# Attention loop: small steps of positions, placing, routing, statistics and scatters spread anew over the eight slots of an iteration

### What is the reference?

```python
x = x + 0.5 * _L0_ffn_ref(_layernorm(x), ...)     # phase 1: attention + experts
x = x + _L0_attn_ref(_layernorm(x), ...)          # retention, between the phases
x = x + 0.5 * _L0_ffn_ref(_layernorm(x), ...)     # phase 2: attention + experts

def _L0_ffn_ref(src, ...):
    q = (src @ Wq + bq).reshape(B, T, 16, 8)      # k and v alike
    ...
    probs = jax.nn.softmax(scores, axis=-1)
    attn = jnp.einsum('bhqk,bkhd->bqhd', probs, v).reshape(B, T, D_MODEL)
    attn = attn @ Wo + bo
    x = _layer_norm(src + attn, ln1_g, ln1_b)
    keys = (x @ router_w + router_b)[..., 0]
    expert_idx = jnp.remainder(jnp.floor(keys).astype(jnp.int32), N_EXPERTS)
    ...                                           # one of four experts for each token
    return _layer_norm(x + ff_out, ln2_g, ln2_b)
```

### What was edited?

Steps move to other slots; two copies of ScalarE become one; the order of GpSimd's list changes.

- VectorE, steady state: the statistics of `i + 2` go from slot 2 to slot 0 and their aggregations from slot 5 to slot 4; routing from slots 0, 1 and 2 to slots 1, 2 and 4; the second tile's statistics of `i - 2` from slot 3 to slot 4 and their aggregations from slot 4 to slot 6; the three placing steps from slots 4 and 5 to slot 6.
- TensorE: the position matmuls go from slot 4 to slot 6.
- ScalarE: the copies of expanded q and k become one of 512 columns; the copy of v goes from slot 0 to slot 1.
- GpSimd: scatters are one iteration later (`i - 4`) and stand ahead of the preparation of `i + 2`, which now stands ahead of the layer norm of `i - 2`; each of the two scatters waits for a burst's end.
- The early expert table starts two slots later.

```diff
--- before.py
+++ after.py
@@ -210,6 +210,7 @@
         qk_lo = sb("qk_lo", [P, 2, SEQ], FP32R)
         stacks = sb("stacks", [P, 2 * GROUPS * SEQ], FP32R)
         q_st, k_st = (stacks[:, n * GROUPS * SEQ:(n + 1) * GROUPS * SEQ].rearrange("p (g t) -> p g t", g=GROUPS) for n in range(2))
+        both_st = stacks[:].rearrange("p (n g t) -> p n g t", n=2, g=GROUPS)
         q2_st = sb("q2_st", [P, GROUPS, SEQ], FP32R)
         mx = sb("mx", [P, 2, TT, P], FP32R)
         probs = sb("probs", [P, RING, TT, SEQ])
@@ -577,7 +578,7 @@
 
                 if g == 0:
                     pe.wait_ge(lo_ready, b * 2 + 2)
-                o = take("caac"[g], ex_ready, b * 8 + 2 * g + 2)
+                o = take("caac"[g], ex_ready, b * GROUPS + g + 1)
                 for n in range(2):
                     half = o[:, n * SEQ:(n + 1) * SEQ]
                     pe.matmul(half, sel_r[:, g, 2 * n, :], qk_hi[:, n, :], start=True, stop=False)
@@ -600,7 +601,7 @@
 
                 if first:
                     if h % GH == 0:
-                        pe.wait_ge(ex_ready, b * 8 + 2 * (h // GH) + 2)
+                        pe.wait_ge(ex_ready, b * GROUPS + h // GH + 1)
                     wait(pe, max_done, b * (NH // 2) + h // 2)
                 if second:
                     if h2 % GH == 0:
@@ -786,6 +787,8 @@
                         turn["b"] = (att_ready, i - 1)
                     if live(i - 1, base):
                         turn["a"], turn["c"] = (q2_ready, (i - 1) * 4 + 2), (q2_ready, (i - 1) * 4 + 3)
+                    if live(i - 4, base):
+                        turn["a"] = (pos_ready, (i - 4) * 3 + 1)
                     for p in part:
                         bs, hs = (i, 2 * p - 10) if p >= 5 else (i - 1, 2 * p + 6)
                         if isinstance(i, int) and i == BATCH == base:
@@ -797,6 +800,8 @@
                         if live(i, base) or live(bs, base):
                             score_burst(i, 2 * p, bs, hs, live(i, base), live(bs, base), p if drained(i, base) else None)
                         if p == 0:
+                            if sees_tiles(i - 4, base):
+                                pe.wait_ge(early_ready, base // BATCH * EARLY_STEPS + 1)
                             if live(i, base):
                                 expand(i, 1)
                                 project_v(i)
@@ -823,16 +828,14 @@
                                 expand(i, 3)
                             if live(i - 1, base):
                                 weigh_values(i - 1, 2)
-                            if live(i - 3, base):
-                                position(i - 3, base)
                         elif p == 5:
-                            if sees_tiles(i - 3, base):
-                                pe.wait_ge(early_ready, base // BATCH * EARLY_STEPS + 1)
                             if live(i - 1, base):
                                 weigh_values(i - 1, 3)
                             if live(i, base):
                                 spread_max(i, 1)
                         elif p == 6:
+                            if live(i - 3, base):
+                                position(i - 3, base)
                             if live(i + 1, base):
                                 expand(i + 1, 0)
                             if live(i - 1, base):
@@ -1044,8 +1047,7 @@
                 act.wait_ge(ex_ps, b * 4 + g + 1)
                 wait(act, prob_ps, (b - 1) * (NH // 2) + 2 * g + 2)
                 o = (bank_c, bank_a, bank_a, bank_c)[g]
-                act.activation(q_st[:, g, :], o[:, 0:SEQ], ACT.Copy).then_inc(ex_ready, 1)
-                act.activation(k_st[:, g, :], o[:, SEQ:2 * SEQ], ACT.Identity, bias=ones_col[:]).then_inc(ex_ready, 1)
+                act.activation(both_st[:, :, g, :], o.rearrange("p (n t) -> p n t", n=2), ACT.Identity, bias=ones_col[:]).then_inc(ex_ready, 1)
 
             def shift_q(b, g):
 
@@ -1137,9 +1139,10 @@
                             exp(bs, hs, p if drained(i, base) else None)
                         if p == 0 and live(i, base):
                             out_expand(i, 1)
-                            out_v(i)
                         if p == 0 and live(i - 2, base):
                             out_attT(i - 2, base)
+                        if p == 1 and live(i, base):
+                            out_v(i)
                         if p == 1 and live(i - 1, base):
                             out_pv(i - 1, 0)
                             shift_q(i - 1, 3)
@@ -1323,10 +1326,10 @@
             wv_heads = wqkv[:, 256:512].rearrange("p (h v) -> p h v", h=RH)
             LATER_PARTS = 14
 
-            def layer_norm(b, which, src, dst):
+            def layer_norm(b, which, src, dst, tiles=range(TT)):
 
                 s, done = ln_scratch[which], ln_sem[which]
-                for t in range(TT):
+                for t in tiles:
                     dve.bn_stats(s["six"][:, t, :], src(t)).then_inc(done, 1)
 
             def layer_norm_moments(b, which):
@@ -1444,8 +1447,10 @@
                     step = dve.tensor_tensor(counts[:], counts[:], masks[:], ALU.add)
                 step.then_inc(pos_ready, 1)
 
-            EARLY_AT = {(14, 4): (0,), (14, 5): (1, 2), (14, 6): (3, 4), (14, 7): (5, 6), (15, 0): (7,), (15, 1): (8, 9),
-                        (15, 2): (10,), (15, 3): (11,), (15, 4): (12, 13), (15, 5): (14,), (15, 6): (15,), (15, 7): (16,)}
+            STEADY_ROUTE = ((), (0, 1, 2), (3, 4, 5, 6), (), (7,), (), (), ())
+            DRAINED_ROUTE = ((0, 1, 2), (3, 4), (5, 6, 7), (), (), (), (), ())
+            EARLY_AT = {(14, 6): (0, 1), (14, 7): (2, 3), (15, 0): (4, 5), (15, 1): (6, 7), (15, 2): (8, 9), (15, 3): (10, 11),
+                        (15, 4): (12, 13), (15, 5): (14,), (15, 6): (15,), (15, 7): (16,)}
 
             def early_table(ph, n):
 
@@ -1601,24 +1606,16 @@
                     def x_tile(t):
                         return xs[:, at(i + 2, base), t, :]
                     for p in part:
-                        if p == 4 and live(i - 2, base):
+                        if p == (6 if live(i, base) else 4) and live(i - 2, base):
                             dve.wait_ge(ln1, (i - 2) * 8 + 2)
-                        if p == (3 if ahead(i, base) else 5) and live(i + 2, base):
+                        if p == (3 if ahead(i, base) else 4) and live(i + 2, base):
                             dve.wait_ge(prep_ln, (i + 2) * 8 + 2)
                         if live(i, base):
                             maximum(i, 2 * p)
-                        if p == 0:
-                            if live(i - 3, base):
-                                for n in range(0 if is_last(i - 3, base) else 1, 3):
-                                    route(i - 3, base, n)
-                        elif p == 1:
-                            if live(i - 3, base):
-                                route(i - 3, base, 3)
-                                route(i - 3, base, 4)
-                        elif p == 2:
-                            if live(i - 3, base):
-                                for n in range(5, 8):
-                                    route(i - 3, base, n)
+                        for n in (STEADY_ROUTE if live(i, base) else DRAINED_ROUTE)[p]:
+                            if live(i - 3, base) and (n or is_last(i - 3, base)):
+                                route(i - 3, base, n)
+                        if p == (2 if ahead(i, base) else 0):
                             if live(i + 2, base):
                                 if isinstance(i, int) and i == 0:
                                     dve.wait_ge(ld_xs, 16)
@@ -1626,29 +1623,31 @@
                                     dve.wait_ge(ld_xr, 16)
                                 wait(dve, prep_ln, (i + 2) * 8)
                                 layer_norm(i + 2, "prep", x_tile, None)
-                        elif p == 3:
+                        if p == 3:
                             if live(i + 2, base) and ahead(i, base):
                                 layer_norm_moments(i + 2, "prep")
                             if live(i - 2, base):
                                 add_attention(i - 2, base)
                             if live(i - 2, base):
-                                layer_norm(i - 2, "ln1", lambda t: y1[:, t, :], None)
+                                layer_norm(i - 2, "ln1", lambda t: y1[:, t, :], None, range(1) if live(i, base) else range(TT))
                         elif p == 4:
-                            if live(i - 2, base):
+                            if live(i - 2, base) and live(i, base):
+                                layer_norm(i - 2, "ln1", lambda t: y1[:, t, :], None, range(1, TT))
+                            elif live(i - 2, base):
                                 layer_norm_moments(i - 2, "ln1")
                             if is_last(i - 2, base):
                                 last_scale(i - 2)
-                            if live(i - 3, base):
```

(38 more changed lines are left out.)

### What does the profiler show before the change?

The page is one execution under the profiler, slowest core; times in us unless marked ns, Lnnn a source line. Parts: engine busy times, 40 slices in busy tenths (PEclk is TensorE's granted clock), DMA queues, the critical chain, the costliest instruction groups (busy, mean ns, idle before and its releaser), DMA issues.

```text
span 926.4 us, 26219 instructions
## 1 busy us (share of the span) xinstructions
PE 808.8 (87%) x8479; PEld 605.9 (65%) x8479; DVE 743.4 (80%) x1841; ACT 656.2 (71%) x1370; POOL 540.2 (58%) x866
## 2 busy tenths in 40 slices
PE   4989989999998789579999988999889988888894
PEld 3656656666665689557878766666666666657894
DVE  4688888888887778659898876788888888877985
ACT  2578888888877578534545555988888888884884
POOL 4126566466473666726777773365665665646666
PEclk9999999999999999879999998999999999998997
DMA  9995699000004569230000000000000000046781
GB/s 275 376 418 123 146 414 400 18 11 23 12 18 132 152 200 286 83 92 1 1 0 0 0 2 1 1 13 13 12 23 11 14 20 11 21 139 185 215 260 51
DMA packets 41814, 96.65 MB, mean 104 GB/s; under 512 B 5224, under 2 KB 25470, under 8 KB 37260
## 3 DMA queue, kind: packets, MB, share of 16 engines
q1 hardware_dynamic: 36236, 83.11, 27.7%
q0 software_dynamic: 5504, 12.63, 3.8%
HBM read 43.64 MB, written 53.13 MB: 104 GB/s over the span
## 4 chain that ended last, share of the span: by engine, by line
PE 46%; DVE 20%; issue 18%; POOL 9%; ACT 3%; DMA 2%; DVEq 1%; SPq 0%; POOLq 0%; ACTq 0%
DVE mx L1371 11%; PE duo L590 10%; PE duo L647 8%; DVE qk_lo L1360 3%; PE duo L583 3%; PE duo L584 2%; PE duo L897 2%; POOL x_mid L1960 2%; PE duo L876 2%; POOL out L1960 2%; PE duo L628 2%; PE duo L885 2%; PE duo L855 2%; PE duo L858 1%; PE duo L934 1%
## 5 line engine op out<-in xcount | busy, mean ns | idle before, releaser
L1371 DVE TENSOR_REDUCE mx<-duo 128x4 fp32r<-128x1024 f32 x256 | 312.3, 1220 | 78.1 <-PE duo L590 68.3
L1062 ACT ACTIVATE probs<-duo 128x1024 f32<-128x1024 f32 x256 | 262.9, 1028 | 59.1 <-PE duo L596 53.4
L590 PE MATMUL duo<-stacks 32*128 32x256 f32 x1024 | 132.5, 335 | 50.6 <-DVE mx L1371 38.3
L647 PE MATMUL duo<-probs,v_st 128*32 128x256 f32 x2048 | 141.8, 396 | 0.2
L590 PEld LDWEIGHTS duo<-stacks 32*128 32x128 f32 x1024 | 80.8, 190 | 88.8 <-issue 46.0
L596 PE MATMUL duo<-q_st,stacks 32*128 32x256 f32 x1024 | 131.1, 334 | 0.1
L1843 POOL TENSOR_TENSOR a_ln<-mv_ln,eps_ln 128x2 f32<-128x2 f32 x32 | 6.2, 195 | 161.3 <-DVE mv_ln L1336 161.2
L583 PE MATMUL duo<-qk_hi,sel_r 128*128 128x256 f32 x256 | 81.3, 339 | 8.6 <-DVE qk_lo L1360 8.6
L739 PE MATMUL duo<-w,xs 128*128 x608 | 78.6, 285 | 4.4 <-issue 2.2
L647 PEld LDWEIGHTS duo<-probs,v_st 128*32 128x32 f32 x2048 | 54.5, 111 | 41.8 <-issue 4.4
L596 PEld LDWEIGHTS duo<-q_st,stacks 32*128 32x128 f32 x1024 | 77.8, 187 | 1.4 <-ACT probs L1062 0.5
(11 more groups left out here) (223 smaller groups left out, 2073.8 us busy)
## 6 DMA issues: line engine op xcount, KB each, us to landing
x_sorted<-ret SPq DMA_DIRECT2D x2, 17476.0 KB, 53.0
wbuf<-w_pack SPq DMA_DIRECT2D x38, 512.0 KB
ret<-x_sorted SPq DMA_DIRECT2D x22, 257.0 KB
stacks<-x_sorted SPq DMA_DIRECT2D x12, 257.0 KB
wside<-w_pack SPq DMA_DIRECT2D x38, 66.0 KB
w_pack<-wbuf SPq DMA_DIRECT2D x2, 1024.0 KB, 8.0
decay_rows<-prow SPq DMA_DIRECT2D x1, 1536.0 KB
xs<-x_sorted SPq DMA_DIRECT2D x4, 257.0 KB
```

Source lines behind the costliest of these rows:

```text
L590: return pe.matmul(score_bank[h % 2][:, t * SEQ:(t + 1) * SEQ], q_st[r:r + 32, g, t * P:(t + 1) * P], k_st[r:r + 32, g, :], start=True, st ...
L647: last = pe.matmul(into[32 * j:32 * j + 32, :], v_st[:, half, t, first:first + VC], probs[:, (g * GH + j) % RING, t, :], start=(t == 0 and ...
L1062: act.activation(probs[:, h % RING:h % RING + 2, :, :], duo_now[:].rearrange("p (n t q) -> p n t q", n=2, t=TT), ACT.Exp, scale=SCALE).the ...
L1371: dve.tensor_reduce(rows, score_duo[:].rearrange("p (n t k) -> p n t k", n=2, t=TT), AX.X, ALU.max, negate=True).then_inc(max_done, 1)
```

### What were the times without the change?

| what | value |
|---|---|
| median time, 3 runs | 917.77 us |
| the profiled execution, its time and its span | 928.22 us, 926.4 us |
| busy, share of the span: TensorE, VectorE, ScalarE, GpSimd | 87%, 80%, 71%, 58% |
| the same for 150 to 275 us, in the first attention phase | 113.17, 107.10, 105.04, 77.38 us of 125 |
| maxima (256 of them, 128 a phase) | 312.3 us busy, 1220 ns each |
| exponentials (256) | 262.9 us busy, 1028 ns each |
| VectorE idle before a maximum for a burst, whole span | 68.3 us |
| TensorE idle before a burst for a maximum, whole span | 38.3 us |

### What did the forecast say?

The prediction took the round trip of burst, maximum and next burst to bound the attention phases. Its terms netted 0.75 us an iteration, taken as 0.45, over some 26 iterations: 12 us less, 906 us, range 898 to 916 us.

### What happened to the run time?

The kernel now needs 2.4% less time.

The changed kernel takes 0.9764 of the time of the one before (95% interval 0.9729 to 0.9799). On the 917.77 us of before that is 896.1 us (0.9764 x 917.77), some 21.7 us less. The ratio leaves out disturbed executions; those that are left of the changed kernel lie between 894.6 and 904.9 us.

The account below looks back on a forecast made before the run.

Parts of the forecast that it names:

- The bound: Attention phases: burst, maximum, next burst bind; about 1.95 us bare against 2.12 us a slot, 1.4 us an iteration reachable.
- Slot 6's maximum: Placing and an aggregation leave from before this maximum, which started 1.02 us after its burst instead of 0.55: 0.45 us gained.
- Slot 3: VectorE's statistics leave from before this slot's maximum, where TensorE idled 0.38 us before the next burst: 0.2 us gained.
- The slot after it: Slot after slot 3: half of slot 3's later statistics leave it, then TensorE's own list bounds: 0.15 us gained.
- The placing in slot 6: About 0.8 us of VectorE aggregation and placing in a gap of 0.65 us: 0.15 us lost, in slot 7.
- The joined copy: Spares ScalarE part of 385 ns four times an iteration, of which about 0.1 us is on the path.
- The deduction: Net gain an iteration cut from 0.75 us to 0.45 us, because TensorE and ScalarE stand close behind in most slots.
- The number of iterations, 26: Some 26 iterations of the two attention phases were taken as steady, for 12 us less in all.
- GpSimd's order "has slack and gives nothing itself": GpSimd's new list order was claimed to have slack and to give no gain by itself.
- The way to the other side: Last rows reach expert tiles late at each phase's end; slot 7's maximum slips over 0.3 us every iteration: 923 us.

### Why was the prediction right on the direction and too small on the size?

The main cause of the 2.4% is that small steps of VectorE no longer stand ahead of the maximum that the next burst waits for. Moved alone on the kernel before, the placing with its position matmuls and one aggregation gave a ratio of 0.9821 (0.9735 to 0.9906) and took 0.66 us from an iteration of 17.07 us, without a change to the instructions of ScalarE or GpSimd or their order. The whole change took 1.23 us, to 15.84. The other half goes with the statistics of the layer norms: with them in their new slots and routing, placing and position matmuls back in the old ones, the maxima after slots 2 and 3 follow in 1.89 and 1.98 us, where the kernel before has 2.17 and 2.27. This half was not moved alone on the kernel before, so its size is not measured cleanly. A smaller part is TensorE's: from the burst of slot 4 to that of slot 5 the changed kernel takes 2.11 us, and 2.29 with the position matmuls back in slot 4, right ahead of the burst.

- **The bound.** The prediction said that the phases are bound by the round trip of burst, maximum, burst. This held: the busy time of TensorE, VectorE and ScalarE changed by less than 1% each, and the slots went from 2.12 to 2.01 us. Of the 1.4 us between the iteration before and eight bare round trips, which the prediction called reachable, 1.23 were reached.
- **Slot 6's maximum.** Its start after the burst was to lose 0.45 us; the step from slot 5's maximum to it lost 0.39 (2.41 to 2.02). The size was near, the reason only in part: with placing and routing put back in the changed kernel this step is 2.08 us, so some 0.33 of the 0.39 are the aggregation and a sum of counts that GpSimd had slowed from 0.16 to 0.33 us.
- **Slot 3.** The statistics ahead of its maximum were to give 0.2 us; the step from slot 2's maximum to it lost 0.16 (2.172 to 2.016).
- **The slot after it.** It was to give 0.15 us, since TensorE's own list would then bound. The step gave 0.29 (2.27 to 1.98). TensorE's list was taken for longer than it is: from slot 3's burst to slot 4's it is 1.95 us in the changed kernel against 2.26 before.
- **The placing in slot 6.** It was to cost 0.15 us, as 0.8 us of work in a gap of 0.65. The work took 0.68 us (212.38 to 213.06) and ended 0.07 us before the maximum could start. The step from slot 6's maximum to slot 7's got shorter, 1.97 to 1.87.
- **The joined copy.** It was to give 0.1 us. With two copies put back in the changed kernel the iteration took 15.78 us, no longer than with one: it gives nothing.
- **What was not in the sum.** The step from slot 1's maximum to slot 2's fell by 0.22 us (2.186 to 1.962). In the kernel before it was 2.40 to 2.52 us in 7 of the 18 iterations read and 2.00 to 2.13 in the others. In the seven, ScalarE's copy of the expansion in slot 0 started 0.43 to 0.52 us after the exponential ahead of it had ended, and the next exponential was late by as much. One of them, with the idle time before it in brackets:

```profile
126.08 0.38 ACT L1047 ACTIVATE stacks<-duo 128x256 fp32r<-128x256 f32 x1 [0.52 <-PE duo L584]
```

In the changed kernel, and with only placing and aggregation moved, no iteration has this. What sets it off was not isolated; in both, ScalarE's first copy of an expansion has no semaphore signal of its own any more. The one trace of the kernel before is of an execution of 928.22 us, 8.7 us above the median, so it is not shown that all of the 0.22 us come from the change.
- **The step that failed.** "Net 0.75 us; I take 0.45 us, because TensorE and ScalarE stand close behind in most slots." The deduction was the main error: the neighbours did not hold the bursts, six of eight of which follow in 1.92 to 1.98 us in the changed kernel, and the iteration lost 1.23 us. Beyond the deduction the sum itself was 0.48 us short, mostly by the three terms above: slot 1 (0.22), the placing (0.25) and the slot after slot 3 (0.14), less the joined copy (0.1). The number of iterations, 26, was too high. The third iteration of each phase gained only 0.2 us and the fourth 0.6; from the third on the two stretches lost 24.9 us, which is 20 times 1.23. So 12 us were forecast where the ratio gives 21.7, and 896.1 us lies below the range that began at 898.
- **GpSimd's order "has slack and gives nothing itself".** Whether it gives anything by itself was not run; the rest can't stand without it. With GpSimd's list put back alone the kernel took 1082.64 us, as VectorE's statistics in slot 0 waited 6.76 us for a normalisation. With ScalarE's put back alone it took 942.44 us, as the copy of v waited 1.6 us for GpSimd. With the statistics put back alone it took 953.45 us.
- **The way to the other side** did not come about: from the last maximum of the second phase to the end it was 103.3 us before and 101.6 us after, and slot 7's maximum did not slip.

### What carries over to other kernels?

In a kernel of slots, read for each slot what stands between the end of one critical instruction and the start of the next on the same engine, and move what can wait to a slot with a gap; add the parts up as the timeline shows them, and don't shave the sum for neighbours whose idle time has not been read. Ask of each small step also what it meets on the other engines: the same sum took 0.16 us in one place and 0.33 to 0.61 in others.

Such a move goes with a place in the partners' lists. Before one moves, follow its reader and the owner of its buffer: here the changed kernel with VectorE's, ScalarE's or GpSimd's part, the statistics, or routing and placing put back ended 0.6% to 17.5% above the kernel before (the 0.6% within its noise), where the whole change gains 2.4%. Only the joined copy and the hold of the scatters could be put back at no cost.

### What did the runs show of the hardware that was not expected?

A step of 8 columns can cost as much as one of 256. The sum of the counts reads two small SBUF tensors; columns are count, min/median/max in ns, first and last start. In the kernel before, then with only the placing and an aggregation moved, then in the changed kernel, each from 100 to 280 us:

```profile
L1444 DVE TENSOR_TENSOR counts<-counts,masks x11: 251/320/635, 103.2 to 272.5; 128x8 bf16<-128x8 bf16 x11
```

```profile
L1447 DVE TENSOR_TENSOR counts<-counts,masks x11: 152/514/614, 99.9 to 263.0; 128x8 bf16<-128x8 bf16 x11
```

```profile
L1447 DVE TENSOR_TENSOR counts<-counts,masks x12: 151/160/161, 101.7 to 278.7; 128x8 bf16<-128x8 bf16 x12
```

In the second kernel the sum at 198.09 us ran for 0.61 us, to 198.70, while GpSimd ran a product of 256 columns from 197.96 to 198.69: they end together. In the changed kernel GpSimd has only instructions of two columns when the sum runs (212.90 to 213.06 us). The Trainium skill, "SBUF — State Buffer", section "SBUF: two separate sides", says that VectorE with two SBUF inputs and a GpSimd instruction that reads SBUF take one port pair in turn, each for its whole length; these rows agree, with 0.61 us against 0.16.

VectorE, ScalarE and GpSimd held everything behind a step that waited. With GpSimd's list put back VectorE was idle for 6.76 us before statistics that no maximum needed, while the burst for the next maximum had run at 190.89 us and that maximum started at 197.93. With ScalarE's steps put back its copy of v held the exponentials behind it for 1.6 us, and with the statistics put back GpSimd stood for up to 6.2 us ahead of its other work. The Trainium skill, "PSUM — Partial Sum Buffer", section "Engine vs sequencer instructions", calls the queues of these three engines strict FIFO; the trace agrees.

The granted clock at the opening of the second phase differed between three kernels that do nearly the same work there: 0.82 over 19 us in the profile before and 0.67 over 22 us in the one after, and 0.91 over the 19 us that opened it in the run with two copies. The first iteration of the phase took 19.15, 21.79 and 17.63 us in that order. That is several us, as much as some of the parts that were to be told apart. Each kernel has one trace, so how far this goes within one kernel is not shown.
